# A two-layer graph network on one core: a gathered tile moved to ScalarE in 12 chunks, flags loaded for two chunks at a time, edge positions compared slot by slot

### What does this kernel compute?

```python
# layer 0
e = leaky_relu((s_src[src] + s_dst[dst] + bias) * scaling, 0.2)
exp_e = exp(e - segment_max(e, dst)[dst])
alpha = exp_e / (segment_sum(exp_e, dst)[dst] + 1e-09)
h_neigh = segment_sum((x @ W1.T + b1)[src] * alpha[:, None], dst)
h_out = leaky_relu(x + h_neigh + (x * h_neigh) @ W2.T + b2, 0.2)
# layer 1
eh = edge_h @ W_fcr.T
alpha = segment_softmax(eh, dst)
agg = segment_sum(alpha * (h[src] + eh), dst)
h_new = relu(where(deg > 0, agg + h @ loop_W, h))
```

### Which lines change?

GpSimd leaves out slot 6 of every 16th chunk of layer 0 (12 chunks, 16 to 192); ScalarE fetches its 128 rows, eight in each of the 16 steps ahead, and copies them into the ring. ScalarE's loop body grows to 16 steps, and its factor exponential moves one step later. Flags are loaded for two chunks in one transfer per half, in both layers. In layer 0 VectorE compares the positions in eight instructions of 32 columns, one per slot, where it was one of 256; `relC` is held in f32 for it.

```diff
@@ constants
+WIDE = 2 * UNROLL
+SECOND = [k for k in range(WIDE, NCH - 2, WIDE)]
+RPS = P // WIDE
...
+def pair(m, u, lag):
+
+    d = u - lag
+    return d // 2 % 4, m * (UNROLL // 8) + d // 8, d % 2 * CH
...
@@ def run_steps
-def run_steps(eng, lags, step, ahead=0):
+def run_steps(eng, lags, step, ahead=0, body=UNROLL):
 
     total = NCH + lags
-    loops = (NCH - HEAD - ahead) // UNROLL
+    loops = (NCH - HEAD - ahead) // body
+    per = body // UNROLL
     for s in range(HEAD):
         step(s // UNROLL, s % UNROLL)
-    with eng.Fori(HEAD // UNROLL, HEAD // UNROLL + loops) as m:
-        for u in range(UNROLL):
-            step(m, u)
-    for s in range(HEAD + loops * UNROLL, total):
+    with eng.Fori(HEAD // UNROLL, HEAD // UNROLL + loops * per, per) as m:
+        for b in range(per):
+            for u in range(UNROLL):
+                if per == 1:
+                    step(m, u)
+                else:
+                    step(m + b, u, b)
+    for s in range(HEAD + loops * body, total):
         step(s // UNROLL, s % UNROLL)
...
@@ tiles
-        relC = sb("relC", [P, T], bf16)
+        relC = sb("relC", [P, T])
...
+        landed_act = sb("landed_act", [P, XW])
+        src_act = sb("src_act", [1, HW], i32)
...
-        neg = [sb(f"neg{i}", [P, CH + 1], bf16) for i in range(4)]
+        neg = [sb(f"neg{i}", [P, 2 * CH + 1], bf16) for i in range(4)]
...
@@ GpSimd, gather
                     for s in whole_slots(k // UNROLL, k)[:SPC - aided(k)]:
+                        if L is layers[0] and k in SECOND and s == SPC - 2:
+                            continue
...
@@ ScalarE, load_flags
-                k, s4, n4, _, _ = lagged(m, u, lag)
-                if live(m, k):
-                    if late(m, n4):
-                        act.wait_ge(L["max_done"], k - 3)
+                k, _, _, _, _ = lagged(m, u, lag)
+                p4, n8, off = pair(m, u, lag)
+                if live(m, k) and not off:
+                    if late(m, n8):
+                        act.wait_ge(L["max_done"], k - 6)
                     for h in range(2):
-                        part = negd[ds(h * HALF + k * CH, CH)].rearrange("(a e) -> a e", a=1)
-                        act.dma_start(neg[s4][h * D:(h + 1) * D, 0:CH], part.to_broadcast([D, CH])).then_inc(L[f"neg_loaded_{s4}"], 16)
+                        part = negd[ds(h * HALF + k * CH, 2 * CH)].rearrange("(a e) -> a e", a=1)
+                        act.dma_start(neg[p4][h * D:(h + 1) * D, 0:2 * CH], part.to_broadcast([D, 2 * CH])).then_inc(L[f"neg_loaded_{p4}"], 16)
...
@@ ScalarE, new functions
+            def keep_act(L, m, u, b, zz, w, freed):
+
+                k = m * UNROLL + u
+                if u == 0 and (b == 0 if not isinstance(m, int) else k in SECOND):
+                    act.wait_ge(L["act_rows"], m * (8 * P))
+                    act.wait_ge(freed, k - NZ + 1)
+                    act.activation(zz[0][:, SPC - 2, 0:w], landed_act[:, 0:w], ACT.Copy).then_inc(s_act_kept, 2)
+
+            def fetch_act(L, m, u, b, tab, w):
...
+                apart(act)
+                _, at_ = nc.values_load_multi_w_load_instructions(
+                    src_act[0:1, u * RPS:(u + 1) * RPS], engines=[act.engine], min_val=0, max_val=N - 1,
+                    skip_runtime_bounds_check_because="src holds node numbers")
+                for p in range(RPS):
+                    row = b * HW + u * RPS + p
+                    act.dma_start(landed_act[row:row + 1, 0:w], tab[ds(at_[p], 1), :]).then_inc(L["act_rows"], 16)
...
@@ ScalarE, step0
                 keep_rows(L, m, u, z0, XW, L["sum_done"])
+                exp_fac(L, m, u, 4)
...
-                exp_fac(L, m, u, 3)
                 load_flags(L, m, u, 0)
+                keep_act(L, m, u, b, z0, XW, L["sum_done"])
+                fetch_act(L, m, u, b, xtab, XW)
...
-            run_steps(act, 6, step0)
+            act.wait_ge(s_xtd, 32)
+            list_act(SECOND[0], 0)
+            run_steps(act, 6, step0, ahead=WIDE, body=WIDE)
...
@@ VectorE, rows_landed, scans
+                if L is layers[0] and z8 == 0 and late(m, n8 - 1):
+                    dve.wait_ge(s_act_kept, 2 * L["second_so_far"] + n8 - 1)
...
-                dve.tensor_tensor_scan(forward, neg[s4][:, 0:CH], scores, prev, ALU.add, ALU.max).then_inc(L["fwd_done"], 1)
+                dve.tensor_tensor_scan(forward, neg[p4][:, off:off + CH], scores, prev, ALU.add, ALU.max).then_inc(L["fwd_done"], 1)
...
@@ VectorE, step0
                     with dve.If(reach < NW):
-                        dve.tensor_tensor(ohn[s4], iota[:, 0:NW].unsqueeze(1).to_broadcast([P, SPC, NW]),
-                                          table(relC, k).unsqueeze(2).to_broadcast([P, SPC, NW]), ALU.is_equal).then_inc(s_sdst_edge, 1)
+                        for s in range(SPC):
+                            one = dve.tensor_scalar(ohn[s4][:, s, :], iota[:, 0:NW], relC[:, ds(k * SPC + s, 1)], None, ALU.is_equal)
+                        one.then_inc(s_sdst_edge, 1)
```

More of the change, by code:

```diff
@@ L291, in gnn_kernel @@
             "onehot_ready", "sum_done", "acc_done", "aligned", "n_product", "sum_ready", "rows_done",
-            "dve_epi", "centred", "squared", "var_ready", "std_ready", "join_product", "join_part", "join_done", "join_ready", "join_exp", "rows_low", "rows_high", "rows_kept", "row_list")
+            "dve_epi", "centred", "squared", "var_ready", "std_ready", "join_product", "join_part", "join_done", "join_ready", "join_exp", "rows_low", "rows_high", "act_rows")
         own = (("xn_ready", "prodT", "prodTs", "w2_product", "x1_ready", "x1_kept", "x1T", "x1Ts", "h_product", "hl_product",
@@ L297, in gnn_kernel @@
             layers.append({n: sem(f"{n}{L}") for n in both_layers + own[L]})
+            layers[L]["aided_so_far"] = L * len(AIDED)
+            layers[L]["second_so_far"] = L * len(SECOND)
+        s_rows_kept = sem("rows_kept")
+        s_row_list = sem("row_list")
+        s_act_kept = sem("act_rows_kept")
+        s_act_list = sem("act_row_list")
         s_sdst_edge = sem("sdst_of_edges")
@@ L410, in list_rows @@
                 sp.dma_start(src_row[:, :],
-                             src[ds(i * (NZ * CH) + first, P)].rearrange("(a e) -> a e", a=1)).then_inc(L["row_list"], 16)
+                             src[ds(i * (NZ * CH) + first, P)].rearrange("(a e) -> a e", a=1)).then_inc(s_row_list, 16)
             def fetch_rows(L, tab, w, i):
-                sp.wait_ge(L["row_list"], i * 16 + 16)
+                sp.wait_ge(s_row_list, (L["aided_so_far"] + i) * 16 + 16)
                 for half, done in enumerate(("rows_low", "rows_high")):
                     if not isinstance(i, int):
-                        sp.wait_ge(L["rows_kept"], 2 * i + half - 1)
+                        sp.wait_ge(s_rows_kept, 2 * (L["aided_so_far"] + i) + half - 1)
                     apart(sp)
@@ L470, in _ @@
             g.iota(iota_i[:, :], pattern=[[1, P]], base=0, channel_multiplier=0).then_inc(s_const, 1)
-            for t, value in ((ones[:, :], 1.0), (zring.rearrange("p (s c) -> p s c", c=XW)[:, :, D:D + 1], 1.0), (zero[:, :], 0.0), (tiny[:, :], 1e-30), (WRd[:, :], 0.0), (bndM[:, :], -BIG), (neg[0][:, CH:CH + 1], 0.0),
-                             (neg[1][:, CH:CH + 1], 0.0), (neg[2][:, CH:CH + 1], 0.0), (neg[3][:, CH:CH + 1], 0.0), (W1b[:, :], 0.0), (xs[:, NT - 1, :], 0.0),
+            for t, value in ((ones[:, :], 1.0), (zring.rearrange("p (s c) -> p s c", c=XW)[:, :, D:D + 1], 1.0), (zero[:, :], 0.0), (tiny[:, :], 1e-30), (WRd[:, :], 0.0), (bndM[:, :], -BIG), (neg[0][:, 2 * CH:2 * CH + 1], 0.0),
+                             (neg[1][:, 2 * CH:2 * CH + 1], 0.0), (neg[2][:, 2 * CH:2 * CH + 1], 0.0), (neg[3][:, 2 * CH:2 * CH + 1], 0.0), (W1b[:, :], 0.0), (xs[:, NT - 1, :], 0.0),
                              (W2d[:, :], 0.0), (WHd[:, :], 0.0), (WLd[:, :], 0.0)):
@@ L484, in gather @@
                                              bass.IndirectOffsetOnAxis(ap=srcT[0:rows_, k * SPC + s:k * SPC + s + 1], axis=0)
-                                             ).then_inc(L[f"z_loaded_{k % NZ}"], 16)
+                                             ).then_inc(L[f"z_loaded_{k % NZ}"], 32 if L is layers[0] and k in SECOND and s == 0 else 16)
             g.wait_ge(s_srcT, 1)
@@ L591, in keep_rows, with list_act, step0 @@
                         act.activation(zz[NZ - 1][half * HW:(half + 1) * HW, SPC - 1, 0:w], landed[half * HW:(half + 1) * HW, 0:w],
-                                       ACT.Copy).then_inc(L["rows_kept"], 1)
-            def step0(m, u):
+                                       ACT.Copy).then_inc(s_rows_kept, 1)
+            def list_act(k, half):
+                act.dma_start(src_act[:, :], src[ds(k * CH + 3 * P + half * HW, HW)].rearrange("(a e) -> a e", a=1)).then_inc(s_act_list, 16)
+            def keep_act(L, m, u, b, zz, w, freed):
[5 more added lines that the diff above has]
+            def fetch_act(L, m, u, b, tab, w):
```

(26 more changed lines are left out.)

### Where does the old version spend its time?

One profiled execution on the slowest core, in us unless ns is written; L12 is line 12 of the kernel. 1 busy time (PEld: TensorE's weight loads), 2 busy tenths in 40 slices (PEclk: granted clock), 3 DMA queues, 4 the chain that ended last, 5 costly groups with the idle time before them and its releaser, 6 DMA issues.

```text
span 4169.7 us, 80898 instructions
## 1 busy us (share of the span) xinstructions
PE 2992.0 (72%) x15386; PEld 2708.1 (65%) x15387; DVE 2431.0 (58%) x5319; ACT 635.8 (15%) x1605; POOL 3049.8 (73%) x3229
## 2 busy tenths in 40 slices
PE   3766666666666666666778778878877878877784
PEld 2766666666666666666767666767766767666664
DVE  6665555555555555555665555555555555555556
ACT  1110110110000000100231111111111111111112
POOL 6777777777777777777357777777777777777774
PEclk9999999999999999999976666666667666667765
DMA  5221222111221112221033232323323222232321
GB/s 144 43 45 43 43 41 43 41 43 42 42 43 41 41 43 43 42 43 41 20 73 69 66 69 66 68 66 70 69 66 69 67 68 68 67 70 66 69 67 27
DMA packets 413811, 234.05 MB, mean 56 GB/s; under 512 B 303447, under 2 KB 361604, under 8 KB 412901
## 3 DMA queue, kind: packets, MB, share of 16 engines
q0 software_dynamic: 101632, 105.79, 13.2%
q10 hardware_dynamic: 280118, 107.61, 10.1%
q1 hardware_dynamic: 31406, 15.06, 1.5%
HBM read 222.86 MB, written 5.30 MB: 55 GB/s over the span
## 4 chain that ended last, share of the span: by engine, by line
POOL 65%; issue 23%; DVE 5%; PE 3%; DMA 2%; DVEq 2%; ACT 1%; SPq 0%; ACTq 0%
POOL zring L483 65%; DVEq L340 1%; PE ps L794 1%; DVE ps L1072 1%; DVE arena L1074 1%; DMA zring<-xtab,srcT 1%; PE ps L814 1%; PE ps L823 1%; DVE arena L1364 0%; PE ps L839 0%; DVE ps L1150 0%; PE ps L769 0%; DMA wl<-in_L_gnn_W_att_b_dram 0%; DVE arena L1155 0%; DMA negd<-arena 0%
## 5 line engine op out<-in xcount | busy, mean ns | idle before, releaser
L483 POOL DMA_INDIRECT zring<-htab,srcT x1588 | 1504.6, 948 | 504.7 <-issue 484.0
L483 POOL DMA_INDIRECT zring<-xtab,srcT x1524 | 1448.6, 951 | 464.8 <-issue 460.2
L814 PE MATMUL ps<-ident,arena 128*128 128x128 f32 x1616 | 419.3, 441 | 484.2 <-ACT arena L609 484.2
L794 PE MATMUL ps<-arena,big 128*128 128x32 f32 x3232 | 607.5, 356 | 213.1 <-issue 108.9
L794 PEld LDWEIGHTS ps<-arena,big 128*128 128x128 f32 x3232 | 586.5, 281 | 250.1 <-issue 250.0
L814 PEld LDWEIGHTS ps<-ident,arena 128*128 128x128 f32 x1616 | 360.2, 328 | 510.8 <-ACT arena L609 441.4
L1072 DVE TENSOR_TENSOR_SCAN ps<-neg,arena,ps 128x512 f32<-128x512 bf16 x402 | 518.0, 1289 | 59.7 <-issue 32.3
L794 PE MATMUL ps<-arena,zring 128*65 128x32 f32 x3232 | 395.6, 297 | 197.4 <-DVE acc L1121 102.1
L794 PEld LDWEIGHTS ps<-arena,zring 128*65 128x65 f32 x3232 | 370.8, 229 | 212.7 <-issue 212.7
L1074 DVE TENSOR_TENSOR_SCAN arena<-neg,ps 128x512 f32<-128x512 bf16 x404 | 493.1, 1220 | 13.8
L769 PEld LDWEIGHTS ps<-drop,pick 128*128 128x128 f32 x1616 | 372.1, 300 | 172.2 <-issue 172.2
(11 more groups left out here) (180 smaller groups left out, 2639.0 us busy)
## 6 DMA issues: line engine op xcount, KB each, us to landing
neg<-negd ACTq DMA_DIRECT2D x808, 64.0 KB
landed<-xtab SPq DMA_DIRECT2D x3072, 0.3 KB
landed<-htab SPq DMA_DIRECT2D x3072, 0.2 KB
big<-in_edge_attr_dram ACTq DMA_DIRECT2D x202, 128.0 KB
arena<-in_edge_attr_dram ACTq DMA_DIRECT2D x200, 128.0 KB
zring<-htab,srcT POOLq DMA_INDIRECT x1588
zring<-xtab,srcT POOLq DMA_INDIRECT x1524, 2.4
big<-sdd SPq DMA_DIRECT2D x1, 3136.0 KB, 11.9
```

Source lines behind the costliest of these rows:

```text
L483: g.indirect_dma_start(zz[k % NZ][0:rows_, s, 0:w], None, tab[:, :], bass.IndirectOffsetOnAxis(ap=srcT[0:rows_, k * SPC + s:k * SPC + s + ...
L794: last = pe.matmul(bank(5 + s % 2, 0, NW)[0:rows_, :], lhs[b][:, s, 0:rows_], oh[s2][:, s, 0:NW], start=s < 2, stop=s >= SPC - 2)
L814: last = pe.matmul(bank(s2, i * P, (i + 1) * P), eb[:, i * P:(i + 1) * P], ident[:, :], start=True, stop=True)
```

### How long did it take before?

| | value |
|---|---|
| median of three runs | 4165.35 us |
| the profiled execution, its own time | 4171.48 us |
| the profiled execution, span of the core | 4169.7 us |
| GpSimd (POOL) busy | 3049.8 us, 73% |
| TensorE matmul (PE) busy | 2992.0 us, 72% |
| VectorE (DVE) busy | 2431.0 us, 58% |
| ScalarE (ACT) busy | 635.8 us, 15% |
| mean granted TensorE clock | 0.831 of full |

### Did it help?

The edit cost 2.7% of the run time.

| | before | after |
|---|---|---|
| median, same chip | 4164.99 us (4 runs) | 4275.18 us (4 runs, 4273.94 to 4278.17) |
| ratio, 95% interval | | 1.0267 (1.0249 to 1.0284) |
| span of the profiled execution | 4169.7 us | 4272.2 us |
| first gather of layer 1 starts at | 2113.1 us | 2211.4 us |
| chunks that VectorE finishes from 200 to 2000 us | 184, 9.78 us each | 175, 10.29 us each |

The change makes the kernel 110 us slower. The spans of the two profiled executions differ by 4272.2 - 4169.7 = 102.5 us, and 2211.4 - 2113.1 = 98.3 us of these have gone by when layer 1 begins its gathers. So layer 0 holds the loss. Counted by chunks it is 1800 / 175 - 1800 / 184 = 0.503 us each, and 0.503 x 202 = 102 us.

The account below looks back on a forecast made before the run. GpSimd's row gathers were taken to bound the kernel. Its 15 us saving would be hidden behind VectorE's loss of 46 to about 100 us, pulled to about +40 us: 4205 us predicted, range 4148 to 4285 us.

Parts of the forecast that it names:

- GpSimd saves 12 x 1.25 us = 15 us, hidden if VectorE is slower: GpSimd, first layer: one gather fewer in each of 12 chunks saves 15 us, hidden if VectorE becomes the slower engine.
- ScalarE's row transfers stay off the path: ScalarE: about 8 row transfers a step, 4.2 us, fit a step of about 10 us; nothing expected on the path.
- VectorE has 0.44 us a chunk to give: VectorE: its wait for gathered rows, 81.5 us in 184 chunks or 0.44 us each, can absorb added work.
- Eight comparisons add 0.7 to 1.0 us: VectorE: eight comparisons take 1.1 to 1.4 us instead of 0.44 us, 0.7 to 1.0 us more a chunk.
- the discount to about +40 us: VectorE: operations of 32 columns may follow each other a little closer, pulling the likeliest case to about +40 us.
- The forecast's sum of rows: VectorE: added comparison time beyond its 0.44 us wait, over 184 chunks, loses 46 us to about 100 us.
- The way to a faster kernel that the forecast named: VectorE: comparisons 0.10 us apart stay within 0.44 us, GpSimd's 15 us arrive whole, 4150 us; chance of faster 0.31.

### Why the forecast had the sign right and the size too small

**The main cause of the measured 110 us.** In layer 0 GpSimd's gathers set the pace before, a chunk in 9.78 us, and VectorE waited for the gathered rows 0.44 us a chunk. One comparison of 256 columns (0.44 us) became eight of 32 columns (1.33 us), and the idle time ahead of them grew from 1.24 to 1.53 us: 1.18 us more. So VectorE became the slower engine, with a chunk in 10.29 us. Between 200 and 2000 us its wait for rows fell from 81.5 us to nothing, and GpSimd's wait for a free place in the ring rose from 4.6 to 115.0 us. With only the comparison put back to one instruction, the rest of the change kept, the kernel took 4157.2 us against 4169.7 us of before; with the eight comparisons (and the positions in f32 for them) as the only change it took 4291.9 us.

**GpSimd saves 12 x 1.25 us = 15 us, hidden if VectorE is slower.** Right. With the comparison put back the last gather of layer 0 started 14.3 us earlier and the kernel was 12.5 us faster. In the full change it is hidden: the last gather starts 63.6 us later than before, since GpSimd waits for places in the ring. The full change loses 12 us less than the comparison alone (110 against 122 us), but that lies in VectorE's stop at the ends of the loop passes.

**ScalarE's row transfers stay off the path.** Right. Eight were issued in 3.1 to 3.4 us of a step of about 10 us, and with the comparison put back the kernel lost nothing by them. Not foreseen: in that run VectorE's pause at the end of a loop pass grew from 4.63 to 5.05 us, and 8 of 22 such pauses ended with the factor exponential that ScalarE now takes one step later. It is 0.05 us a chunk, and VectorE's wait for rows paid for it.

**VectorE has 0.44 us a chunk to give.** Right as far as it was tested. Four comparisons of 64 columns add 0.21 us a chunk, 42 us in all, and the kernel took 4163.2 us against 4166.8 us, while VectorE's wait for rows fell from 0.44 to 0.18 us a chunk. Under the eight comparisons it gave 0.17 us more than this wait, from other idle times that grew shorter.

**Eight comparisons add 0.7 to 1.0 us.** Right for the block: 1.33 - 0.44 = 0.89 us, with 0.155 us from one to the next, in the middle of the 0.13 to 0.17 us read from neighbouring rows. The idle time ahead of the block, 0.29 us more, was put at nothing. That computing eight addresses may add to the cost came true, but not in the block: with fixed addresses, the positions of chunk 0 compared in every chunk, the block stayed at 1.34 us, and the idle time ahead of it fell by 0.29 us a chunk. The kernel gained 16 us, less than that, as later idle times grew by 0.13 us.

**The step that failed: the discount to about +40 us.** The forecast's sum of rows gave 46 to about 100 us of loss, and its likeliest case was then put below all of it, on the thought that operations of 32 columns "may follow each other a little closer". No row said so, and they did not: they came 0.155 us apart, and the kernel lost 110 us. The sum itself was also short in two terms. It left out the idle time ahead of the block. And it counted 184 chunks, which are those between 200 and 2000 us, where layer 0 has 202; that alone turns 46 to 103 us into 50 to 113 us. The sum that the trace after the change gives is 0.89 + 0.29 us for the comparison, less 0.46 us of waiting used up, less 0.17 us of shorter idle times ahead of the window additions (1.40 to 1.32 us), the edge scores (0.08 to 0.03 us) and the weighting (0.46 to 0.42 us). That is 0.55 us a chunk, beside 0.50 us counted by chunks, whose rounding to a whole chunk is worth 0.06 us. Times 202 the two are 112 and 102 us.

The way to a faster kernel that the forecast named, comparisons 0.10 us apart within VectorE's 0.44 us, did not add up by its own rows: 0.24 + 7 x 0.10 - 0.44 = 0.50 us is already more than 0.44 us. They came 0.155 us apart.

The Trainium skill, page "VectorE: DVE Perf Modes", section "The TRN2 errata — SBUF-src ops pay a fixed extra latency per instruction", says that many small tiles pay a latency each which one large tile pays once. The trace agrees in kind: the same 256 columns took 0.44 us in one instruction, 0.65 us in four and 1.33 us in the eight, which are of another operation (a column against one scalar; eight of the first operation were not run). The section "The DRAIN you can't avoid" of that page says that the next operation does not start until the pipe is empty, and that a next operation which is not held starts earlier. The trace agrees with the second: starts lie 0.155 us apart while each instruction is shown for 0.246 us, so by these records they overlap.

VectorE's pause at the end of each loop pass, 4.6 us once in eight chunks before the change, takes 0.58 us a chunk. Without it, by this sum, 0.44 + 0.58 = 1.02 us a chunk would have been free instead of 0.44 us, an estimate; steps without a pause last from 8.5 us. The Trainium skill, page "Runtime: NRT & Kernel Launch", section "Instruction fetch mechanics", says that a taken branch to code outside the fetched window stalls until that code has come. The place of the pause fits it; that this is its cause was not tested.

### What carries over to other kernels?

Read from the trace how long the engine next to the bottleneck waits for it per chunk: work within that wait can be added for nothing (0.21 of 0.44 us a chunk was), and work well beyond it makes that engine the slower one and hides whatever the bottleneck was relieved of. Here 1.18 us more cost 0.50 to 0.55 us a chunk; the rest came out of that wait and, 0.17 us, out of other idle times. How busy the engine is on average does not show this: VectorE was 58% busy before, with GpSimd at 73%. When such an engine gets more instructions for the same columns, cost them by the spacing of neighbouring small instructions, multiply by all the chunks of the stage and not by those of the window read, and keep that sum; don't discount it without a row. A bundle of changes is best taken apart: here the rest won 12.5 us by itself and the comparison lost 122 us.

### What did the runs show of the hardware that was not expected?

TensorE's granted clock in layer 0 stood at 1.00 (2.4 GHz) in the profiled execution before and at 0.50 (1.2 GHz) in the one after. That is not the work of the change. The same kernel ran at either level: of 16 executions of the kernel before, nine had a mean granted clock of 0.58 to 0.59 and seven of 0.83, and of the four of the changed kernel one had 0.83 and three 0.58. In the profiled executions a mean of 0.83 goes with 1.00 in layer 0, and one of 0.58 to 0.59 with 0.50. Nor does it cost anything here: the medians of those nine and seven are 4169.8 and 4168.3 us, and the changed kernel took 4278.2 us at 0.83 and 4273.9 to 4275.5 us at 0.58. The f32 matmuls of 128 columns lasted 441 ns on average at either level between 1000 and 1800 us. They are modelled ends in part, but the engines that wait for them did not slow down either. Rows of TensorE before (at 1.00) and with only the comparison put back to one instruction (at 0.50), 1000 to 1800 us:

```profile
L814 PE MATMUL ps<-ident,arena 128*128 128x128 f32 x648 | 168.2, 441 | 193.2 <-ACT arena L609 193.2
```

```profile
L878 PE MATMUL ps<-ident,arena 128*128 128x128 f32 x656 | 170.1, 441 | 191.3 <-ACT arena L670 191.3
```

The Trainium skill, page "TensorE: Matmul & The Clock Gate", section "Part 1: The HAM clock gate (the "warmup" mystery)", gives the same two levels, 1.2 and 2.4 GHz. The array was as busy at the one as at the other: 529.3 us of 800 on average with the comparison put back (0.50), 526.4 us before (1.00). What decides between the levels in this kernel is open. A clock that halves between two profiles is no proof of a cost, nor that the change did it, until repeated executions of one kernel have been compared.

Eight register operations of 57 ns each, one ahead of every comparison, cost the block nothing, since they ran while VectorE executed the instruction before. Without them the block took 1.34 us against 1.33 us with them; what became shorter was the idle time ahead of it.
